# One level of Strassen's algorithm in the four layers of a perceptron

## The diff under test

One level of Strassen's algorithm is put into each of the four layers. The rows go through in 4 blocks of 1024, in two halves; outputs and inputs of a layer are halved too, and seven products of half-sized matrices stand where there were eight. GpSimd adds or subtracts the quadrants of the weights (five products of seven) and of the activations (five of seven). The split into `hi` and `lo` is made of the sums, and anew for every product: a slab of eight weight squares at a time, with one, two or four activation tiles (one in the first two layers, two in the third, four in the fourth). Two slabs of weights and four activation tiles are kept. All eight PSUM banks are in use, and three products start on banks that hold another product (M4 on M2, M7 on M1, M5 on M3). VectorE and ScalarE put the results together from the banks; activations are kept in SBUF unsplit.

In the middle steps of a product the matmuls go over all its banks with hi x hi, then with hi x lo, then with lo x hi; in its first and last step they go bank by bank. The loops over blocks and slabs are unrolled. Weights are loaded 720 times (512 KB each). The core of the diff:

```diff
+SLAB = 1024
+RAWS = 4
+SLABS = 2
+TILES = 4
+SUMS = 2
+PASSES = 3
...
+PRODUCTS = {
+    "M1": (((0, 0), (1, 1)), ALU.add, ((0, 0), (1, 1)), ALU.add),
+    "M2": (((1, 0), (1, 1)), ALU.add, ((0, 0),), None),
+    "M3": (((0, 0),), None, ((0, 1), (1, 1)), ALU.subtract),
+    "M4": (((1, 1),), None, ((1, 0), (0, 0)), ALU.subtract),
+    "M5": (((0, 0), (0, 1)), ALU.add, ((1, 1),), None),
+    "M6": (((1, 0), (0, 0)), ALU.subtract, ((0, 0), (0, 1)), ALU.add),
+    "M7": (((0, 1), (1, 1)), ALU.subtract, ((1, 0), (1, 1)), ALU.add),
+}
+CONTINUES = {"M4": "M2", "M7": "M1", "M5": "M3"}
...
+    adjacent = ("M2", "M4", "M1", "M7", "M3", "M5", "M6")
+    plan = (
+        (adjacent, dict.fromkeys(adjacent, 0), (1, 1), "M6"),
+        (adjacent, dict.fromkeys(adjacent, 0), (1, 1), "M6"),
+        (("M2", "M1", "M4", "M7", "M3", "M5", "M6"),
+         {"M2": 0, "M4": 0, "M3": 0, "M5": 0, "M1": 4, "M7": 4, "M6": 4}, (0, 0), "M6"),
+        (("M2", "M6", "M4", "M1", "M3", "M7", "M5"),
+         {"M2": 0, "M4": 0, "M6": 2, "M3": 2, "M5": 2, "M1": 4, "M7": 4}, (0, 0), "M3"),
+    )
...
+    order_of_slabs = [(b, la, i, s) for b in range(blocks) for la in layers for i in range(7) for s in range(la.slabs)]
...
+        odd = sb("odd", [P, 2, 2, 8, N])
+        even = sb("even", [P, 2, 2, 8, N])
+        x_raw = sb("x_raw", [P, k_in, 2, N])
+        stage = sb("stage", [P, RAWS, SLAB])
+        w_hi, w_lo = sb("w_hi", [P, SLABS, SLAB], F32R), sb("w_lo", [P, SLABS, SLAB], F32R)
+        joined = sb("joined", [P, SUMS, N])
+        t_hi, t_lo = sb("t_hi", [P, TILES, N], F32R), sb("t_lo", [P, TILES, N], F32R)
...
+            for b, la, i, s in order_of_slabs:
+                w_quadrants, w_op, quadrants, op = PRODUCTS[la.order[i]]
+                if w_op is not None:
+                    q = raw_at(b, la, i, s)
+                    for j in range(2):
+                        pool.wait_ge(stage_loaded[(q + j) % RAWS], 16 * ((q + j) // RAWS + 1))
+                    first, second = stage[:, q % RAWS, :], stage[:, (q + 1) % RAWS, :]
+                    nc.gpsimd.tensor_tensor(first, first, second, w_op).then_inc(w_joined, 1)
+                if op is None:
+                    continue
+                for k in range(s * la.steps, (s + 1) * la.steps):
+                    n = sum_at(b, la, i, k)
+                    for quadrant in quadrants:
+                        wait_operand(pool, b, la, quadrant, k)
+                    if n >= SUMS:
+                        pool.wait_ge(tile_ready, tile_of_sum[n - SUMS] + 1)
+                    nc.gpsimd.tensor_tensor(joined[:, n % SUMS, :], operand(la, quadrants[0], k),
+                                            operand(la, quadrants[1], k), op).then_inc(tile_joined, 1)
...
+                for j, (o, k) in enumerate(PRODUCTS[la.order[i]][0]):
+                    q = raw_at(b, la, i, s) + j
+                    if q >= RAWS:
+                        sp.wait_ge(w_ready, slab_of_raw[q - RAWS] + 1)
+                    at = la.at("w") + (o * 2 + k) * la.slabs + s
...
+            def split_slab(b, la, i, s):
+                g = slab_at(b, la, i, s)
+                q = raw_at(b, la, i, s)
+                if len(PRODUCTS[la.order[i]][0]) == 2:
+                    act.wait_ge(w_joined, pair_at(b, la, i, s) + 1)
+                else:
+                    act.wait_ge(stage_loaded[q % RAWS], 16 * (q // RAWS + 1))
+                if g >= SLABS:
...
+                    act.wait_ge(pe_done, used_at[tile_at(b0, la0, i0, (s0 + 1) * la0.steps - 1)])
+                nc.scalar.activation(w_hi[:, g % SLABS, :], stage[:, q % RAWS, :], ACT.Copy).then_inc(w_hi_done, 1)
...
+            def split_tile(b, la, i, k):
+                n = tile_at(b, la, i, k)
+                quadrants = PRODUCTS[la.order[i]][2]
+                if len(quadrants) == 2:
+                    at = sum_at(b, la, i, k)
+                    act.wait_ge(tile_joined, at + 1)
+                    source = joined[:, at % SUMS, :]
+                else:
+                    wait_operand(act, b, la, quadrants[0], k)
+                    source = operand(la, quadrants[0], k)
+                if n >= TILES:
+                    act.wait_ge(pe_done, used_at[n - TILES])
+                nc.scalar.activation(t_hi[:, n % TILES, :], source, ACT.Copy).then_inc(tile_hi_done, 1)
...
+            def finish(b, la, m):
+                for f in range(la.ft):
+                    source = bank[la.banks[m] + f]
+                    if m == "M2":
+                        wait_bank(act, b, la, m, f)
+                        nc.scalar.activation(target(la, *la.z, f), source[:], ACT.Copy, scale=-1.0).then_inc(act_done, 1)
+                    if m == "M4":
+                        act.wait_ge(dve_done, dve_count(b, la, "M4", f))
+                        nc.scalar.activation(target(la, 1, 0, f), source[:], ACT.Relu,
+                                             bias=bias_column(la, 1, f)).then_inc(act_done, 1)
+                    if m == "M5":
+                        act.wait_ge(dve_done, dve_count(b, la, "M5", f))
+                        nc.scalar.activation(target(la, 0, 1, f), source[:], ACT.Relu,
+                                             bias=bias_column(la, 0, f)).then_inc(act_done, 1)
+                if m == "M5":
+                    for f in range(la.ft):
+                        c11 = target(la, 0, 0, f)
+                        nc.scalar.activation(c11, c11, ACT.Relu, bias=bias_column(la, 0, f)).then_inc(act_done, 1)
+                if m == la.c22_by:
+                    for f in range(la.ft):
+                        c22 = target(la, 1, 1, f)
+                        act.wait_ge(dve_done, dve_count(b, la, "M3 again" if m == "M3" else m, f))
+                        nc.scalar.activation(c22, c22, ACT.Relu, bias=bias_column(la, 1, f)).then_inc(act_done, 1)
+            def copy_x_sums(b):
...
+            copy_x_sums(0)
+            prepare(0)
+            for g, (b, la, i, s) in enumerate(order_of_slabs):
+                if g + 1 < len(order_of_slabs):
+                    prepare(g + 1)
...
+            def split_slab(b, la, i, s):
+                g = slab_at(b, la, i, s)
+                q = raw_at(b, la, i, s)
+                dve.wait_ge(w_hi_done, g + 1)
+                nc.vector.tensor_tensor(w_lo[:, g % SLABS, :], stage[:, q % RAWS, :],
+                                        w_hi[:, g % SLABS, :].bitcast(F32), ALU.subtract).then_inc(w_ready, 1)
...
+            def split_tile(b, la, i, k):
+                n = tile_at(b, la, i, k)
+                quadrants = PRODUCTS[la.order[i]][2]
+                source = joined[:, sum_at(b, la, i, k) % SUMS, :] if len(quadrants) == 2 else operand(la, quadrants[0], k)
+                dve.wait_ge(tile_hi_done, n + 1)
+                nc.vector.tensor_tensor(t_lo[:, n % TILES, :], source,
+                                        t_hi[:, n % TILES, :].bitcast(F32), ALU.subtract).then_inc(tile_ready, 1)
...
+            def finish(b, la, m):
+                first_of_c22 = la.order[min(la.order.index("M1"), la.order.index("M6"))]
+                for f in range(la.ft):
+                    source = bank[la.banks[m] + f][:]
+                    z, c11, c22 = target(la, *la.z, f), target(la, 0, 0, f), target(la, 1, 1, f)
+                    if m == "M2":
+                        continue
+                    wait_bank(dve, b, la, m, f)
+                    if la is L4 and m in ("M3", "M7", "M5"):
+                        earlier = {"M3": "M1", "M7": "M3 again", "M5": "M7"}[m]
+                        dve.wait_ge(dve_done, dve_count(b, la, earlier, f))
+                    if m == "M4":
+                        nc.vector.tensor_tensor(c11, source, z, ALU.add).then_inc(dve_done, 1)
+                    if m in ("M1", "M6"):
+                        if m == first_of_c22:
+                            dve.wait_ge(act_done, act_count(b, la, "Z", f))
+                            nc.vector.tensor_tensor(c22, source, z, ALU.add).then_inc(dve_done, 1)
                         else:
-                            dve.wait_ge(chunk_ready, RELUS + n)
-                            nc.vector.scalar_tensor_tensor(acc[:], r, cols[:, w_out + c:w_out + c + 1], acc[:],
-                                                           ALU.mult, ALU.add).then_inc(chunk_ready, 1)
...
-                quads(dve, layers[2], third)
-                quads(dve, layers[3], lambda q, _: quad(layers[3], b, q, has_next))
-                split_out(b)
+                            nc.vector.tensor_tensor(c22, source, c22, ALU.add).then_inc(dve_done, 1)
+                    if m == "M7":
+                        nc.vector.tensor_tensor(c11, source, c11, ALU.add).then_inc(dve_done, 1)
+                    if m == "M3":
+                        nc.vector.tensor_tensor(c11, source, c11, ALU.add).then_inc(dve_done, 1)
+                        nc.vector.tensor_tensor(c22, source, c22, ALU.add).then_inc(dve_done, 1)
...
```

(244 more changed lines are left out.)

367 lines of the change are left out of this document (165 added, 202 removed).

## The program it belongs to

```python
xw = x @ cross_w
h = x * xw[:, None] + cross_b + x
h = relu(h @ W1.T + b1)   # 512 -> 2048
h = relu(h @ W2.T + b2)   # 2048 -> 2048
h = relu(h @ W3.T + b3)   # 2048 -> 1024
h = relu(h @ W4.T + b4)   # 1024 -> 512
return h @ Wo.T + bo      # 512 -> 1
```

## Where the time went without the edit

| what | value |
| --- | --- |
| time, median of two runs | 2643.22 us (2642.42 to 2644.01) |
| span of the profiled execution | 2643.0 us |
| TensorE matmuls (PE) | 2622.9 us busy, 99%, 11552 matmuls |
| TensorE weight loads (PEld) | 2169.7 us, 82% |
| VectorE (DVE) | 950.9 us, 36%, 1028 instructions |
| ScalarE (ACT) | 901.6 us, 34%, 1157 instructions |
| GpSimd (POOL) | 0.4 us, 5 instructions |
| weight loads from HBM | 480 of 512 KB, median 3.3 us from issue to landing |
| DMA | 260.42 MB, mean 99 GB/s, packets take 29.7% of 16 engines' span |

### Profiler output for the unedited kernel

How to read it: one execution, slowest core, us unless ns; L and a number is a source line. 1 busy time by engine, 2 the same in 40 slices (tenths; PEclk the granted TensorE clock), 3 DMA queues, 4 the chain that set the end, 5 groups by cost and what they waited for, 6 DMA issues and landing times.

```text
span 2643.0 us, 32916 instructions
## 1 busy us (share of the span) xinstructions
PE 2622.9 (99%) x11552; PEld 2169.7 (82%) x11552; DVE 950.9 (36%) x1028; ACT 901.6 (34%) x1157; POOL 0.4 (0%) x5
## 2 busy tenths in 40 slices
PE   7999999999999999999999999999999999999999
PEld 6888888888888888888888888888888888888887
DVE  5323443234422344223452234522344223442222
ACT  5322353223422335322252333422234333352222
POOL 0000000000000000000000000000000000000000
PEclk9999999999999999999999999999999999999999
DMA  4232332232332223222233222322223222222221
GB/s 136 96 96 96 100 110 100 95 96 95 111 101 98 95 95 109 97 95 95 96 110 97 99 97 95 111 95 96 97 96 115 95 95 95 95 96 95 95 97 54
DMA packets 70888, 260.42 MB, mean 99 GB/s; under 512 B 8010, under 2 KB 8010, under 8 KB 69970
## 3 DMA queue, kind: packets, MB, share of 16 engines
q1 hardware_dynamic: 70866, 260.12, 29.7%
HBM read 260.08 MB, written 0.02 MB: 98 GB/s over the span
## 4 chain that ended last, share of the span: by engine, by line
PE 99%; DVE 0%; DMA 0%; SPq 0%; ACT 0%; issue 0%; DVEq 0%
PE bank L404 33%; PE bank L405 33%; PE bank L406 33%; DMA stage<-w_tiles 0%; PE bank L412 0%; PE bank L413 0%; DVE x_raw L328 0%; SPq L193 0%; DVE w_lo L247 0%; DVE feat_lo L334 0%; DVE relu L323 0%; ACT w_hi L205 0%; DVE acc L268 0%; DVE out_row L352 0%; DVE acc_lo L344 0%
## 5 line engine op out<-in xcount | busy, mean ns | idle before, releaser
L404 PE MATMUL bank<-odd_hi,w_hi 128*128 128x512 f32 x2304 | 896.3, 389 | 0.0
L405 PE MATMUL bank<-odd_lo,w_hi 128*128 128x512 f32 x2304 | 896.3, 389 | 0.0
L406 PE MATMUL bank<-odd_hi,w_lo 128*128 128x512 f32 x2304 | 896.3, 389 | 0.0
L247 DVE TENSOR_TENSOR w_lo<-stage,w_hi 128x1024 fp32r<-128x1024 f32 x480 | 588.0, 1225 | 522.4 <-ACT w_hi L205 488.9
L205 ACT ACTIVATE w_hi<-stage 128x1024 fp32r<-128x1024 f32 x480 | 509.6, 1062 | 602.0 <-PE bank L406 589.6
L218 ACT ACTIVATE relu<-bank,cols 128x512 f32<-128x512 f32 x352 | 242.8, 690 | 1128.7 <-PE bank L406 1128.7
L404 PEld LDWEIGHTS bank<-odd_hi,w_hi 128*128 128x128 f32 x2304 | 432.4, 188 | 90.0
L406 PEld LDWEIGHTS bank<-odd_hi,w_lo 128*128 128x128 f32 x2304 | 432.4, 188 | 89.8
L405 PEld LDWEIGHTS bank<-odd_lo,w_hi 128*128 128x128 f32 x2304 | 432.4, 188 | 89.6
L404 PE MATMUL bank<-even_hi,w_hi 128*128 128x512 f32 x1024 | 398.3, 389 | 0.0
L405 PE MATMUL bank<-even_lo,w_hi 128*128 128x512 f32 x1024 | 398.3, 389 | 0.0
(11 more groups left out here) (34 smaller groups left out, 452.3 us busy)
## 6 DMA issues: line engine op xcount, KB each, us to landing
stage<-w_tiles SPq DMA_DIRECT2D x480, 512.0 KB, 3.3
x_raw<-x SPq DMA_DIRECT2D x7, 1024.0 KB, 6.1
x_raw<-x SPq DMA_DIRECT2D x4, 256.0 KB, 4.2
out<-out_row SPq DMA_DIRECT2D x8, 2.0 KB
cols<-columns SPq DMA_DIRECT2D x1, 28.0 KB, 1.9
bias_out<-out_bias SPq DMA_DIRECT2D x1, 0.0 KB
```

Of the source, the lines that this page charges most:

```text
L247: nc.vector.tensor_tensor(w_lo[:, slot, :], stage[:, slot % STAGES, :], w_hi[:, slot, :].bitcast(F32), ALU.subtract).then_inc(w_split, 1)
L404: nc.tensor.matmul(target[:], wh, hi[:, k, :], start=k == 0, stop=False)
L405: nc.tensor.matmul(target[:], wh, lo[:, k, :], start=False, stop=False)
L406: last = nc.tensor.matmul(target[:], wl, hi[:, k, :], start=False, stop=k == layer.k - 1)
```

## Measured

The edit cost 5.1% of the run time.

The kernel is slower: 2778.57 us (2777.4 to 2779.73) against 2643.22 us, a ratio of 1.051 with a 95% interval of 1.048 to 1.0541. The profiled execution took 2777.8 us.

What follows compares the result with a forecast made beforehand. The prediction took TensorE to bound the kernel from end to end, matmuls being 99% of the chain that ended last. It summed 2643 - 326 + 110 + 20 = 2447 us and predicted 2450 us, between 2350 and 2590.

Steps and rivals of the forecast that it cites:

- the saving: TensorE's layer matmuls: seven products for eight leave 10,080 of 11,520, so 1,440 x 0.2267 = 326 us less.
- the order by terms: Matmuls inside a product: going over the PSUM banks term by term was expected to gain nothing.
- That fits within a product: Weight splits (ScalarE 1.06 us, VectorE 1.23) and activation tiles (0.69 on VectorE, similar on ScalarE) fit a slab's 5.44 us.
- The rival: GpSimd's additions, twice VectorE's time, alternating with its splits: some 220 us more, about 2660 us; chance 0.08 within 2%, 0.08 slower.
- the ends of products: Bank reads after M3, relus after M5 delay splits: 4 to 5 us each, half in narrow layers, 110 us in all.
- Start and tail: Cross layer of 1,024 rows ahead of the first matmul and the longer tail: about 10 us added each.

## Review

### Why the prediction was wrong

**The main cause.** The forecast was 2450 us, and the kernel took 2778.57 us. GpSimd's additions of quadrants, and VectorE's hi/lo subtractions that read two tiles from SBUF, take turns. With no additions the same kernel took 2506.02 us; with additions of two tiles that nothing waits for, 2740.45 us. So 234 of the 273 us that the additions cost came with no instruction waiting for their results. That leans to the high side, since GpSimd was then busy for 1590 us and in the change for 1476. With shorter additions that nothing waits for (each of a tile to itself, 1178 us busy) the kernel took 2658.93 us, 153 us over; on the line between the two, an estimate for 1476 us is 212 us. With GpSimd busy for 1337 us with fills that read nothing, and the splits into `hi` and `lo` waiting for it, the kernel took 2567.39 us, 61 us over the time without additions. Without the additions the kernel is 5% faster than the kernel before, with the waiting alone 3% faster, with the additions 5% slower.

**Right: the saving.** 1,440 matmuls fewer at 0.2267 us were put at 326 us. The time of the remaining ones at that distance fell by 327 us (2611.6 to 2284.9).

**Right: the order by terms does nothing.** This was read from the even distance of the matmuls before, across changes of the bank. With the order put back to bank by bank the kernel took 2780.31 us, and the distance is 0.2267 us in both orders.

**Wrong: the step that failed.** "That fits within a product" counted only ScalarE's and VectorE's time for the splits, 1.06, 1.23 and 0.69 us, against the 5.44 us that TensorE takes for a slab, as if VectorE ran alone. GpSimd's 740 additions got no term in the sum. In the profile after, the 128x512 subtraction takes 1.21 us in the mean, up to 2.92, and the 128x1024 one 1.55 us. Their median and minimum stay at what they were; the long ones all overlap an addition. Wherever that makes a slab late, TensorE stands: its waits for the two subtractions come to 242 us, and to 106 without the additions. With the additions of two tiles that nothing waits for, the excess of the four layers (what the distances of their matmuls hold beyond 0.2267 us each) is 18, 37, 92 and 82 us above that without additions.

**The rival was the mechanism, at too small a chance.** GpSimd "at twice VectorE's time per element, and taking turns with VectorE's splits", with about 2660 us, was given as the strongest way to the other side; 2660 lies within 2% of the kernel before, and that outcome and a slower one had a chance of 0.08 each. The rate was right: an addition takes 2.4 us for 128x1024 and 1.3 us for 128x512 in the median of the undisturbed ones, against VectorE's 1.22 and 0.69. The 220 us that it put on the sharing lies between the estimate of 212 us and the 234 measured. The rest of the gap lies in the term below, in the waiting for late sums in the fourth layer, and in the start. What failed was to leave the only engine without a price out of the likeliest case, when the trace had no row that showed it to be harmless.

**Under-sized, and in part another wait: the ends of products.** In the wide layers, the first two, VectorE owes 16 bank reads after the product M3 and ScalarE 16 relus after M5. This was put at 4 to 5 us each time as a late split, at half of that in the narrow layers, and at 110 us in all. Without GpSimd's additions the excess is 173 us. After M5 the mechanism is the one named: in the second layer ScalarE works 9.8 us through the 16 relus while TensorE stands for 5.5 us. With the slow matmuls behind the stand, such a place holds 6.3 us in the first layer and 7.6 in the second. After M3 the size was right, 4.4 and 3.9 us, but about three quarters of it is another wait: M5 starts on the banks of M3, and its first matmuls wait bank by bank for the 16 reads. The narrow layers came out too small: 31 and 41 us where some 18 each were put. In the fourth, with another order of products, 20 of the 41 us stand at M6, the second product, whose splits come behind the third layer's last relus on ScalarE, and most of the rest at M5 and M3.

**Start and tail.** Put at 20 us together, they grew by 28: the first layer matmul starts at 36.4 us where it started at 16.0 (at 30.1 without the additions; the cross layer's instructions are stretched in the same way, and VectorE is busy for 26.4 us before that start, 20.2 without the additions), and the tail is 14.5 us where it was 6.7.

**What a wait costs beyond itself.** After TensorE has stood, here for 5.83 us, its matmuls come at half the rate for a while. Timeline of TensorE in the fourth layer of the change, and the busy times in 2 us of it (start:end, length, busy us of PE, PEld, DVE, ACT and POOL with their instructions, granted clock, DMA share, GB/s):

```profile
1348.02 0.77 PE L608 MATMUL bank<-t_hi,w_hi 128*128 128x512 f32 x1 [5.83 <-DVE w_lo L357]
1348.58 0.63 PE L610 MATMUL bank<-t_lo,w_hi 128*128 128x512 f32 x1
1349.01 0.63 PE L612 MATMUL bank<-t_hi,w_lo 128*128 128x512 f32 x1
...
1354.23 0.39 PE L608 MATMUL bank<-t_hi,w_hi 128*128 128x512 f32 x1
1354.45 0.39 PE L610 MATMUL bank<-t_lo,w_hi 128*128 128x512 f32 x1
```
```profile
1348.10:1350.10 2.00, 2.00 (x5) 1.61 (x6) 0.42 (x1) 0.41 (x1) 2.00 (x2) 0.50 0.79 238
```

The granted clock is 0.50, the 1.2 GHz level, and the matmuls are 0.43 us apart; by 1354 they are 0.22 to 0.23 us apart again. Over the change, matmuls at about this distance (0.38 to 0.48 us), 0.2 us too long each, account for some 69 us of the excess, and for 26 us in the run without additions. The mean granted clock was 0.964 and 0.986. For the fourth layer of one block of the change, and the same of the run without additions:

```profile
1336.59:1411.65 75.06, 51.45 (x169) 38.64 (x168) 56.10 (x57) 28.61 (x43) 47.19 (x27) 0.82 0.26 92
```
```profile
1212.25:1262.22 49.97, 42.40 (x169) 33.48 (x168) 38.84 (x57) 27.87 (x43) 0.00 (x0) 0.93 0.36 130
```

The 168 matmuls need 38.1 us at full rate. With the additions VectorE is busy for 56.1 us of the 75, without them for 38.8 of the 50, at the same number of instructions.

### What to carry to other kernels

Before arithmetic is moved to an idle engine, look for what it shares with the busy ones: an idle GpSimd row says that nothing was asked of it. Here its additions (2.4 us for 128x1024) held up VectorE's instructions that read two SBUF tiles, and its casts that read one. Compare minimum and median with the maximum of one line: a subtraction of 673/685/2918 ns does not compute more. The time that it is held up stands inside its record as busy time, and its mean hides that. Work that is taken from an engine at 99% leaves the others less time per step, so price every step's side work, and the bursts at its ends, against the shorter step.

### What the runs showed of the hardware

- VectorE's 128x512 subtraction of two SBUF tiles took up to 2.92 us beside GpSimd's additions, 0.69 us beside its fills, and the addition of a PSUM bank to an SBUF tile stayed at 0.68 us beside either.
- Not expected: VectorE's 128x512 cast of one SBUF tile took up to 2.62 us beside the additions and up to 1.17 us beside the fills, against 0.43 us at the most without them.
- GpSimd pays as well: its 128x1024 addition has a minimum of 2.37 us and a mean of 2.67 us in the change.
- The Trainium skill's "GPSIMD Engine Reference", section "Engine selection", puts two-input operations at about twice VectorE's time; the trace agrees, with 2.4 us against 1.22 us.
- Not expected: an addition of a tile to itself took 1.04 us at the least, one of two tiles of the same size 1.26 us.
- At the full granted clock a matmul of 128x512 with a new weight square each starts every 0.2267 us, whether its neighbours write the same bank or eight different ones.
